# Step 0 of a neighbour-mixing kernel: the first batch projected by three one-pass products

## The diff under test

The first batch's step 0 goes through the same `project` as the later steps, with its middle sums in `points[1]`, the two banks that are seeded with the second batch's x afterwards. ScalarE makes the slope from x, the high part, its upscaled copy and a copy of the middle sums in SBUF; VectorE makes `p_up`; POOL makes the low part and the middle part, and subtracts the middle sums (`first_join`). The second batch keeps the full-precision projection, now in banks 6 and 7. The order of ScalarE's, POOL's and TensorE's work in the first third changes with it, and the parts of the two weights are made one by one.

```diff
-        first_proj_ps = [[bank[4], bank[5]], [bank[6], bank[7]]]
+        first_proj_ps = [bank[6], bank[7]]
 # POOL
+            def first_p_neg_lo(t):
+                pool.wait_ge(p_hi_up_ready, t + 1)
+                nc.gpsimd.tensor_tensor(p_neg_lo[0][:, t, :], p_hi_up[:, t, :], p_up[0][:, t, :],
+                                        ALU.subtract).then_inc(p_neg_lo_ready[0], 1)
+            def first_join(h):
+                pool.wait_ge(main_up_ready[0], h + 1)
+                pool.wait_ge(mid_copied, h + 1)
+                nc.gpsimd.tensor_tensor(proj[0][:, tiles_of(h), :], main_up[0][:, tiles_of(h), :],
+                                        mid_sb[:, tiles_of(h), :], ALU.subtract).then_inc(proj_ready[0], 1)
...
-            first_p(0)
-            first_p(1)
+            for t in range(CT):
+                first_p_neg_lo(t)
+                p_mid_tile(0, t, 0)
+            w_neg_lo_part(0)
+            w_mid_part(0)
+            first_p()
             add_self(0)
+            w_neg_lo_part(1)
+            for h in range(2):
+                first_join(h)
+            w_mid_part(1)
             add_self(1)
 # ScalarE
             def seed(b, t):
                 if b == 0:
                     act.wait_ge(keys_made[1], NT - 1 - t)
-                elif t == 0:
-                    act.wait_ge(diag_keys_made[1], NT)
                 else:
-                    act.wait_ge(keys_made[1], 1)
+                    act.wait_ge(mid_copied, t + 1)
+            def copy_mid(h):
+                act.wait_ge(mid_done[0], h + 1)
+                nc.scalar.copy(mid_sb[:, tiles_of(h), :],
+                               points[1][h][:, :].rearrange("q (t c) -> q t c", c=C)).then_inc(mid_copied, 1)
...
             make_near(0, 3)
             copy_keyT(1, 1)
-            seed(1, 0)
-            seed(1, 1)
+            scale_main(0, 0, 0)
+            scale_main(0, 1, 0)
             copy_keyT(1, 2)
             copy_keyT(1, 3)
-            first_split_hi(0, 0)
+            copy_mid(0)
+            copy_mid(1)
             seed(0, 1)
             seed(0, 0)
             make_near(1, 0)
-            first_split_hi(0, 1)
+            split_hi(0, 0, 0)
+            high_eps(1)
+            split_hi(0, 1, 0)
             make_near(1, 1)
+            first_split_hi(0)
+            seed(1, 0)
+            seed(1, 1)
             make_near(1, 2)
-            first_split_hi(1, 0)
+            first_split_hi(1)
             make_near(1, 3)
-            first_split_hi(1, 1)
 # TensorE
             for t in range(DT):
-                if t == 2:
+                if t == 1:
                     spread_norms(1)
                 right(1, 0, t)
...
-            first_project(0, 0, 0)
-
-            pe.wait_ge(keyT_copied[1], 1)
-            transpose_keys(1, 1)
-            transpose_keys(1, 2)
-            first_project(0, 0, 1)
-            for i in range(HALF):
-                first_project(0, 1, i)
+            def last_transposes():
+                pe.wait_ge(keyT_copied[1], 1)
+                transpose_keys(1, 1)
+                transpose_keys(1, 2)
+                pe.wait_ge(w_mid_ready, 1)
+            pe.wait_ge(w_neg_lo_ready, 1)
+            project(0, 0, 0, points[1], last_transposes)
             pe.wait_ge(keyT_copied[1], NT - 1)
             for h in range(2):
-                for i in range(HALF):
-                    first_project(1, h, i)
+                first_project(h)
             for b in range(B):
                 pe.wait_ge(near_ready[b], NT)
-                pe.wait_ge(lo_ready[b], 2)
+                pe.wait_ge(seeded[b], CT)
                 for o in range(CT):
-                    first_mix(b, o)
+                    mix(b, o, 0)
```

More of the change, by code:

```diff
@@ L74, in graph_blocks_kernel @@
         p_mid = [sb(f"p_mid{b}", [P, CT, N], F32R) for b in range(B)]
-        x_over = p_slope
-        x_under = [sb(f"x_under{b}", [P, CT, N], F32) for b in range(B)]
+        p_hi_up = sb("p_hi_up", [P, CT, N], F32)
+        mid_sb = sb("mid_sb", [P, NT, C], F32)
+        x_over = p_slope[1]
+        x_under = sb("x_under", [P, CT, N], F32)
         main_up = [xyz_sb[b][:, 0:DT // 2, :].rearrange("q t (j c) -> q (t j) c", c=C) for b in range(B)]
@@ L132, in graph_blocks_kernel @@
         w_mid_ready = sem("w_mid_ready")
-        x_parts_ready = sems("x_parts_ready", B)
-        p_ready = sems("p_ready", B)
-        projected = sems("projected", B)
+        x_parts_ready = sem("x_parts_ready")
+        p_ready = sem("p_ready")
+        projected = sem("projected")
+        p_hi_up_ready = sem("p_hi_up_ready")
+        mid_copied = sem("mid_copied")
         slope_ready = sems("slope_ready", B)
@@ L162, in tiles_of, with nth @@
             return slice(h * HALF, (h + 1) * HALF)
-        def nth(s, i):
-            return (s - 1) * 2 + i + 1
+        def nth(b, s, i):
+            return (s - b) * 2 + i + 1
         @block.sync
@@ L195, in p_mid_tile, with first_p, w_neg_lo_part, w_mid_part @@
             def p_mid_tile(b, t, s):
-                pool.wait_ge(p_neg_lo_ready[b], nth(s, t))
+                pool.wait_ge(p_neg_lo_ready[b], nth(b, s, t))
                 nc.gpsimd.tensor_tensor(p_mid[b][:, t, :], p_hi[b][:, t, :].bitcast(F32),
                                         p_neg_lo[b][:, t, :].bitcast(F32), ALU.add).then_inc(p_mid_ready[b], 1)
-            def first_p(b):
+            def first_p():
                 for t in range(CT):
-                    pool.wait_ge(x_parts_ready[b], 2 * (t + 1))
-                    nc.gpsimd.tensor_tensor(p_up[b][:, t, :], x_over[b][:, t, :], x_under[b][:, t, :],
-                                            ALU.subtract).then_inc(p_ready[b], 1)
+                    pool.wait_ge(x_parts_ready, 2 * (t + 1))
+                    nc.gpsimd.tensor_tensor(p_up[1][:, t, :], x_over[:, t, :], x_under[:, t, :],
+                                            ALU.subtract).then_inc(p_ready, 1)
+            def first_p_neg_lo(t):
[7 more added lines that the diff above has]
+                                        mid_sb[:, tiles_of(h), :], ALU.subtract).then_inc(proj_ready[0], 1)
+            def w_neg_lo_part(s):
+                pool.wait_ge(w_hi_ready, s + 1)
+                pool.wait_ge(w_ninth_ready, s + 1)
+                nc.gpsimd.tensor_tensor(w_neg_lo[:, s, :, :], w_hi[:, s, :, :].bitcast(F32), w_ninth[:, s, :, :],
+                                        ALU.subtract).then_inc(w_neg_lo_ready, 1)
+            def w_mid_part(s):
+                pool.wait_ge(w_hi_eps_ready, s + 1)
+                pool.wait_ge(w_neg_lo_ready, s + 1)
+                nc.gpsimd.tensor_tensor(w_mid[:, s, :, :], w_hi_eps[:, s, :, :], w_neg_lo[:, s, :, :].bitcast(F32),
+                                        ALU.add).then_inc(w_mid_ready, 1)
             def add_self(b):
@@ L218, in _ @@
                                     base=0, pattern=[[-1, P]], channel_multiplier=1).then_inc(consts_ready, 1)
-            first_p(0)
-            first_p(1)
-            add_self(0)
[L223 to L232, removed]
+            for t in range(CT):
[4 more added lines that the diff above has]
+            first_p()
+            add_self(0)
+            w_neg_lo_part(1)
+            for h in range(2):
+                first_join(h)
+            w_mid_part(1)
             add_self(1)
@@ L252, in seed, with first_split_hi @@
                     act.wait_ge(keys_made[1], NT - 1 - t)
-                elif t == 0:
-                    act.wait_ge(diag_keys_made[1], NT)
                 else:
-                    act.wait_ge(keys_made[1], 1)
+                    act.wait_ge(mid_copied, t + 1)
                 act.wait_ge(x_loaded[b], 16)
                 nc.scalar.copy(points[b][t][:, :], x_sb[b][:, t, :]).then_inc(seeded[b], 1)
[L260 to L263, removed]
+            def first_split_hi(h):
+                act.wait_ge(projected, h + 1)
+                nc.scalar.copy(proj_hi[1][:, tiles_of(h), :],
+                               first_proj_ps[h][:, :].rearrange("q (t c) -> q t c", c=C)).then_inc(hi_ready[1], 1)
             def make_near(b, r):
@@ L268, in make_near, with first_parts, first_slope, first_p_hi_up @@
                                      scale=TAKEN_SCALE, bias=taken_bias[:, 0:1]).then_inc(near_copied[b], 1)
[L270 to L274, removed]
+            def first_parts(t):
+                act.wait_ge(x_loaded[1], 16)
+                nc.scalar.activation(x_over[:, t, :], x_sb[1][:, t, :], ACT.Relu).then_inc(x_parts_ready, 1)
+                nc.scalar.activation(x_under[:, t, :], x_sb[1][:, t, :], ACT.Relu,
+                                     scale=-SLOPE).then_inc(x_parts_ready, 1)
+            def first_slope(t):
+                act.wait_ge(x_loaded[0], 16)
+                nc.scalar.mul(p_slope[0][:, t, :], x_sb[0][:, t, :], UP * SLOPE).then_inc(slope_ready[0], 1)
+            def first_p_hi_up(t):
+                act.wait_ge(p_hi_ready[0], t + 1)
```

(104 more changed lines are left out.)

## What the kernel has to compute

```python
def knn_indices(xyz, k):                       # xyz (2, 512, 512): batch, dims, points
    sq = sum(xyz * xyz, axis=1)
    d2 = sq[:, :, None] + sq[:, None, :] - 2.0 * einsum('bdn,bdm->bnm', xyz, xyz)
    return top_k(-d2, k)[1]

def layer(xyz, points, w_center, w_neighbor):  # points (2, 256, 512), w (2, 256, 256)
    idx = knn_indices(xyz, 8)
    for i in range(4):   # the weights hold two matrices: blocks 1 to 3 take index 1 (clamped)
        ...
        p = leaky_relu(points)                 # slope 0.01
        c = einsum('oi,bin->bon', w_center[i], p)
        gn = einsum('oi,bikn->bokn', w_neighbor[i], gather(p, idx))
        points = (c + gn.sum(axis=2)) / 9.0 + points
    return points
# called twice, with w_center = w_neighbor = fside
```

## The kernel as it stood

| | |
|---|---|
| median of three runs | 134.75 us |
| the profiled execution's own time | 135.29 us |
| its span | 133.5 us |
| TensorE matmuls (PE) busy | 129.3 us, 97% |
| VectorE (DVE) busy | 92.4 us, 69% |
| ScalarE (ACT) busy | 86.0 us, 64% |
| GpSimd (POOL) busy | 50.6 us, 38% |

### One profiled run, no edit

How to read it: one execution, slowest core, us unless ns; L and a number is a source line. 1 busy time by engine, 2 the same in 40 slices (tenths; PEclk the granted TensorE clock), 3 DMA queues, 4 the chain that set the end, 5 groups by cost and what they waited for, 6 DMA issues and landing times.

```text
span 133.5 us, 2173 instructions
## 1 busy us (share of the span) xinstructions
PE 129.3 (97%) x769; PEld 113.5 (85%) x769; DVE 92.4 (69%) x172; ACT 86.0 (64%) x156; POOL 50.6 (38%) x51
## 2 busy tenths in 40 slices
PE   6999999999999999999999999999999999999992
PEld 1997997788889988988898899889988998899881
DVE  0025987995557985798579767877787788769701
ACT  3008599997556866676767676766776677667640
POOL 2003653694075207611670257035603650374000
DMA  4996133133000000000000000000000000000044
GB/s 124 354 382 240 37 57 68 25 75 60 0 0 5 0 2 0 0 0 0 0 0 0 0 0 0 5 0 0 0 0 0 0 0 0 0 5 0 0 157 157
DMA packets 7318, 5.85 MB, mean 44 GB/s; under 512 B 4624, under 2 KB 5392, under 8 KB 7312
## 3 DMA queue, kind: packets, MB, share of 16 engines
q1 hardware_dynamic: 7312, 5.77, 14.1%
HBM read 3.67 MB, written 1.05 MB: 35 GB/s over the span
## 4 chain that ended last, share of the span: by engine, by line
PE 79%; DVE 0%; issue 0%; DVEq 0%
PE bank L604 37%; PE bank L532 20%; PE bank L539 10%; PE bank L592 5%; PE bank L524 5%; PE bank L615 1%; PE bank L518 0%; DVE x_sb L485 0%; DVEq L484 0%
## 5 line engine op out<-in xcount | busy, mean ns | idle before, releaser
L198 POOL TENSOR_TENSOR p_mid<-p_hi,p_neg_lo 128x512 fp32r<-128x512 f32 x28 | 36.2, 1295 | 52.5 <-DVE p_neg_lo L420 52.5
L604 PE MATMUL bank<-near,proj_hi 128*128 128x512 f32 x108 | 33.4, 390 | 0.0
L604 PE MATMUL bank<-near,proj_lo 128*128 128x512 f32 x108 | 33.3, 389 | 0.0
L420 DVE SCALAR_TENSOR_TENSOR p_neg_lo<-p_hi,p_up 128x512 fp32r<-128x512 f32 x28 | 19.4, 692 | 16.0 <-ACT p_hi L288 15.4
L288 ACT ACTIVATE p_hi<-p_up 128x512 fp32r<-128x512 f32 x28 | 17.7, 632 | 16.8 <-DVE p_up L413 16.8
L604 PEld LDWEIGHTS bank<-near,proj_lo 128*128 128x128 f32 x108 | 20.3, 188 | 4.3
L604 PEld LDWEIGHTS bank<-near,proj_hi 128*128 128x128 f32 x108 | 19.8, 188 | 3.7
L297 ACT CAST proj_hi<-xyz_sb 128x512 fp32r<-128x512 f32 x28 | 17.2, 620 | 8.7 <-DVE xyz_sb L428 8.7
L532 PE MATMUL bank<-w_neg_lo,p_neg_lo 128*128 128x256 f32 x112 | 21.4, 283 | 0.0
L532 PE MATMUL bank<-w_hi,p_hi 128*128 128x256 f32 x112 | 21.4, 283 | 0.0
L413 DVE SCALAR_TENSOR_TENSOR p_up<-bank,p_slope 128x512 f32<-128x512 f32 x28 | 19.2, 685 | 3.0 <-ACT p_slope L284 3.0
(11 more groups left out here) (51 smaller groups left out, 116.9 us busy)
## 6 DMA issues: line engine op xcount, KB each, us to landing
xyz_sb<-in_ctx_dram SPq DMA_DIRECT2D x8, 256.0 KB, 5.5
x_sb<-in_x_dram SPq DMA_DIRECT2D x2, 512.0 KB, 5.6
out_dram<-x_sb SPq DMA_DIRECT2D x3, 256.0 KB, 2.0
w_sb<-in_fside_BxSxS_dram SPq DMA_DIRECT2D x2, 256.0 KB, 6.3
out_dram<-x_sb SPq DMA_DIRECT2D x2, 128.0 KB, 1.7
markedT<-marked SPq DMA_TRANSPOSE x8, 2.4
```

What stands on the lines that cost most here:

```text
L198: nc.gpsimd.tensor_tensor(p_mid[b][:, t, :], p_hi[b][:, t, :].bitcast(F32), p_neg_lo[b][:, t, :].bitcast(F32), ALU.add).then_inc(p_mid_rea ...
L420: nc.vector.scalar_tensor_tensor(out=p_neg_lo[b][:, t, :], in0=p_hi[b][:, t, :].bitcast(F32), scalar=UP, in1=p_up[b][:, t, :], op0=ALU.mul ...
L604: mm = nc.tensor.matmul(points[b][o][:, :], part[:, m, rows(o)], near[b][:, m, :], start=False, stop=(h == 1 and part is proj_lo[b] and i ...
```

## Expected

The prediction took TensorE to bound the kernel: -0.6 us saved products, +1.3 us idle before the second mixing, +0.7 us in step 1 make +1.4, shaded to +1.2. It forecast 135.9 us, range 134.2 to 137.2.

## Measured

The kernel now needs 1.1% more time.

The changed kernel takes 136.79 us, the median of four runs (135.88 to 137.09); the kernel before takes 134.89 us beside it (134.39 to 135.62). The ratio is 1.0106 with a 95% interval of 1.0069 to 1.0143: slower by about 1%. The profiled executions are 136.71 us (span 134.9) and 135.29 us (span 133.5).

A forecast was written before the change was run, and what follows sets the result against it.

The forecast's parts named there:

- TensorE's saving of 0.6 us by one-pass products: First batch's projection in step 0: 3.46 us of full-precision records replaced by 2.87 us of main and middle products, saving 0.6 us.
- ScalarE's queue until about 35.7 us: ScalarE from the middle sums' end (27.4 to 27.8 us): 8.3 us of work; last neighbour tile at 35.7, before 33.1.
- One idle of 1.3 us ahead of the second mixing: TensorE, done with the first mixing at 34.9 us, idles 1.3 us until the second may start near 36.2.
- 0.7 us more in step 1: Slope at 35.7 instead of 34.09 us; its four-tile chain runs late into the second batch's projection, costing about 0.7 us.
- a sum of 1.4 us to 1.2: Whole kernel: -0.6 + 1.3 + 0.7 = +1.4 us, shaded to +1.2 because parts may overlap.
- The other side, 134.1 us: Earlier norms and lighter preparation put ScalarE over 1.3 us ahead; saved products show in full. Faster by over 0.5%: 0.15.

## Looking back

### Why the prediction was right, and which of its terms missed

The forecast of a slower kernel, 135.9 us in a range of 134.2 to 137.2, held: 136.79 us was measured, 134.89 us beside it for before.

**The main cause.** The change puts so much work into ScalarE's queue ahead of step 1 (copies of the middle sums, the later seeds of the second batch, the scaled main sums, the weight product) that the queue runs without a gap until the last neighbour tile, and the first slope of step 1 (ScalarE's first product of the points with the slope of the leaky ReLU, which opens the step) starts 1.45 us later than before (11.58 against 10.13 us after the second batch's first key transposes). From that slope a chain of ScalarE and VectorE through the four point tiles, about 2 us each, leads to the second batch's projection. What shows it: with the kernel before left as it was and only four copies that nobody waits for put ahead of that slope, the slope came 1.44 us late and step 1's mixing 1.20 us, and the kernel took 1.0116 times as long (1.0059 to 1.0173), as much as the whole change (1.0106). With the second batch's two seeds taken off ScalarE in the changed kernel, 1.03 us of the 1.22 us came back, by which the change delays step 1's mixing, and the ratio to before was 1.0029 (0.9991 to 1.0067).

**TensorE's saving of 0.6 us by one-pass products: right, and slightly too small.** The first mixing started 0.80 us earlier (7.11 against 7.91 us by the same mark). The products account for 0.6 us of it (32 at 0.216 us before; now 16 at 0.216 and 2.87 us of one-pass products). The other 0.2 us isn't one clear gain: a wait of 0.29 us for keys ahead of the second group of transposes has gone, but a wait of 0.26 us for the last copied keys has come ahead of the second batch's projection, and from the second transposes to the next product it is 0.25 us instead of 0.40.

**ScalarE's queue until about 35.7 us: right.** The slope behind the last tile started at 35.75 us. A part of the match is luck: the forecast let the queue begin at 27.4 us, the early end of its own 27.4 to 27.8, and last 8.3 us; it began at 27.73 us with the first copy of the middle sums and lasted 8.02 us. The two misses of 0.3 us cancel.

**One idle of 1.3 us ahead of the second mixing: the size was right, the place was not.** The forecast let the first mixing run through and put all of the waiting behind it. In fact TensorE lost 0.64 us in the middle of the first mixing (33.49 us instead of 32.39 + 0.46) waiting for a low split, and 0.56 us ahead of the second (36.47 instead of 35.45 + 0.46) waiting for the neighbour tile; together 1.20 us, and some 0.1 us more in the slower pair of products behind each wait. The second mixing started at 36.47 us where 36.2 was forecast. The step that failed was the overlap: the forecast had no term for VectorE's low split (the subtraction that makes the low part of a projection), and the one that the first mixing waited for took 1.38 us instead of its usual 0.69. It added little to the time here. The second mixing began only when the last neighbour tile was ready, and without the first wait TensorE would have waited longer there.

**0.7 us more in step 1: nearly right as a size, misread as a price of its own.** TensorE entered step 1 0.66 us late (16.04 against 15.38) and lost another 0.56 us inside it, which makes 1.22; the forecast had 0.7 and 0.7. But these terms are not independent costs. Step 1's mixing begins when the later of two paths allows: 10.92 us after the first slope or 5.91 us after TensorE's first main product of step 1. In all eight traces this holds to 0.04 us. In the changed kernel the slope's path is the later one (22.50 against 21.95), so the slope alone sets the loss, and the lag and the idle of TensorE are two parts of it. With the slope put ahead of the last neighbour tile, TensorE's entry became 0.49 us later and its idle in step 1 vanished, and the mixing moved by 0.07 us only. Had TensorE waited less in step 0, it would have waited more in step 1. The forecast's last step, from a sum of 1.4 us to 1.2 "as parts may overlap", names no such path; that the marks give 1.22 us is luck in the figure.

**The other side, 134.1 us, needed ScalarE to run over 1.3 us ahead of the forecast's layout.** Its relief was tried with the seeds on VectorE and the weight product moved into idle time. It brought the kernel level with before (ratio 0.9994, 0.9965 to 1.0023), not to 134.1 us. Taking ScalarE out of the way was not all that was needed: the low split beside a busy POOL then held the first mixing back by 0.9 us (the first low products came at 32.25 us, 1.56 us behind the first high ones, where 0.65 us lies between them in the changed kernel) and took back TensorE's saving. Even without that, the saving could not have shown in full. The slope started 0.80 us behind the last neighbour tile, where a full queue puts it 0.63 us behind, so it could come at most 0.17 us earlier, at 10.19; by the slope's path the mixing would then begin at 21.11 against 21.29 before. By this estimate at most 0.2 us of the 0.6 us was to be had with that queue. An ordering that also takes that split away from POOL's work was not tried.

**What didn't matter.** The first batch's long way through the copied middle sums and POOL's subtraction looked like a cost. With the subtraction cut to a quarter of its columns, 1.56 us shorter on POOL, the mixing of step 1 stayed at 22.53 against 22.51 us. That holds for this order only: with one weight product moved out of ScalarE's queue, the first batch's second split started at 30.34 us, just when POOL's second subtraction ended.

### What to carry to other kernels

Before work is saved on the engine that sets the pace, add up, in program order, the queues of the engines that feed it through the stage where the new work lands. A queue without gaps delays whatever stands last in it, even if that is only the first instruction of the next stage; reordering then only picks which consumer is late. And don't add up the waits of one engine as costs: find the paths that meet at the next common point, and take the later one.

### What the runs showed of the hardware

A VectorE subtraction of two SBUF tensors took twice as long while POOL was at work. In the changed kernel the same 128x512 subtraction took 0.69 us while POOL was idle but for the last 0.1 us, and 1.38 us under a large addition of POOL's:

```profile
31.02 0.69 DVE L490 TENSOR_TENSOR proj_lo<-xyz_sb,proj_hi 128x512 fp32r<-128x512 f32 x1 [0.55 <-ACT proj_hi L340]
32.06 1.38 DVE L490 TENSOR_TENSOR proj_lo<-xyz_sb,proj_hi 128x512 fp32r<-128x512 f32 x1 [0.35 <-ACT proj_hi L340]
33.36 0.68 DVE L462 TENSOR_TENSOR proj_lo<-bank,proj_hi 128x512 fp32r<-128x512 f32 x1
```

```profile
31.60 1.30 POOL L234 TENSOR_TENSOR w_mid<-w_hi_eps,w_neg_lo 128x512 fp32r<-128x512 f32 x1 [0.60 <-ACT w_hi_eps L317]
32.85 1.33 POOL L240 TENSOR_TENSOR near<-near,ident 128x128 fp32r<-128x128 f32 x2
```

POOL's addition from 31.60 to 32.90 us kept its usual length. The addition of the identity that followed it at 32.85 us did not: it took 0.91 us, where 0.46 us is usual, and lay under the end of the slow split. The last row of VectorE, with one operand in PSUM, ran beside POOL's addition of the identity at its usual length, and so did the search for the 8 largest keys (0.69 us) beside POOL's subtraction from 28.49 us on. With both reliefs of ScalarE, two splits fell wholly beside POOL's work and took 2.63 us; two take 1.30 us in step 1 of the changed kernel. The first of them started 0.05 us after POOL's large addition (30.43 and 30.38 us) and took 1.76 us; in the changed kernel the same split started 0.58 us ahead of that addition (31.02 and 31.60 us) and took 0.69 us. The Trainium skill, GPSIMD Engine Reference, section Specifications, says that GpSimd shares its SBUF interfaces with VectorE and that they contend where a VectorE instruction has two SBUF inputs. The trace agrees: only the form with two SBUF inputs was slow, 1.38 against 0.69 us. All five variants of the changed kernel show a split slowed in the same way; no run took the overlap away by itself, so the link to POOL is read from the traces and not shown by an experiment of its own.
